# An edge-attention stage: rows rectified on VectorE, division on ScalarE, loads one step sooner

### What does this kernel compute?

```python
h = jnp.maximum(_layernorm(x), 0.0)          # rows that the second layer gets; x is x1 here
# second layer
h = _layernorm(h, ln1_g, ln1_b)              # of rectified rows, so two layernorms in a row
Q, K, V = (h @ WQ.T, h @ WK.T, h @ WV.T)
deg, coords = x[:, -4], x[:, -3:]            # of the rectified rows
s_concat = concatenate([(deg[dst] - deg[src])[:, None], coords[dst] - coords[src]], axis=-1)
xi = relu(Q[dst] + K[src] + s_concat @ WS.T)
logits = xi @ w_a
exp_s = exp(logits - max_per[dst])           # max and sum per dst
alpha = exp_s / (denom[dst] + 1e-09)
z = zeros_like(x).at[dst].add(alpha[:, None] * (V[src] + xi @ WE.T))
gate = sigmoid(deg[:, None] * w_g + b_g)
z = z * (1.0 + gate)
```

### What was edited?

- `centre_rows` on ScalarE (8 ACTIVATE per step, relu of row minus mean, in place) is gone. VectorE's new `rectify` takes the maximum of all 8 rows and their means in one instruction (128 x 1024 per step) into a new tile `U`. The mean is not subtracted: a layernorm that follows is the same for max(x, mean) as for max(x - mean, 0). The four last features, used unnormalised, get the mean subtracted in `scale`, and one small instruction more (`extras_scaled`).
- The division of the sum (128 x 512 per step on VectorE) becomes 4 ACTIVATE of 128 x 128 with a scale per partition on ScalarE (`divide`).
- `XX` holds 4 steps and not 8, since the rows of later stages lie in `U` (8 steps). The row carried to the next step is read from the slot before, and its copy (`carry_over`, 128 x 128) is gone.
- The fetches and loads into `XX` wait for `rectify` of the step 4 before and no longer for TensorE's transposes of the step 8 before. The lags of all later stages and of the table loads are one step smaller.

The core of the diff (names and counters that follow from it are left out):

```diff
-    K_CENTRE = R + 8
-    K_SCALE = 7
+    K_CENTRE = R + 9
+    K_SCALE = 8
-    K_MAIN = B + 4
-    K_CARRY = 1 + B
+    K_MAIN = B + 2
+    K_CARRY = B
...
-        back_row = sb("back_row", [EP, P])
-        XX = sb("XX", [EP, DEEP, R, P])
+        XX = sb("XX", [EP, SLOTS, R, P])
+        U = sb("U", [EP, DEEP, R, P])
...
             def load_old(st):
 
-                need(sp, tr_done, st.m - 7)
+                need(sp, centre_steps, (st.m - 4) * K_CENTRE + 1)
                 stand_alone(sp, loads_passed)
-                sp.dma_start(XX[:, st.wslot, B:R], rows_from[:, steps(st), :]).then_inc(old_in[st.wslot], 16)
+                need(sp, carry_steps, (st.m - 3) * K_CARRY + 1)
+                stand_alone(sp, loads_passed)
+                sp.dma_start(XX[:, st.slot, B:R], rows_from[:, steps(st), :]).then_inc(old_in[st.slot], 16)
...
-            run_steps(sp, NB, [(0, load_index), (3, load_old), (3, load_inner), (10, load_offset), (13, load_out), (15, store_state)], DEEP)
+            run_steps(sp, NB, [(0, load_index), (2, load_old), (2, load_inner), (9, load_offset), (12, load_out), (14, store_state)], DEEP)
...
             def fetch(st):
                 s = st.slot
                 pool.wait_ge(idx_in[s], 16 * (st.k + 1))
-                need(pool, tr_done, st.m - 7)
+                need(pool, centre_steps, (st.m - 4) * K_CENTRE + 1)
                 stand_alone(pool, passed)
                 for t in range(B):
-                    gather(pool, XX[:, st.wslot, t], k.x1_t, IB[:, s, t:t + 1], last_row).then_inc(gat[s], 16)
+                    gather(pool, XX[:, s, t], k.x1_t, IB[:, s, t:t + 1], last_row).then_inc(gat[s], 16)
 
             def write_rows(st):
                 pool.wait_ge(out_in[st.slot], 16 * (st.k + 1))
-                pool.wait_ge(main_steps, (st.m + 1) * K_MAIN)
+                pool.wait_ge(rows_ready, st.m + 1)
...
-            run_steps(pe, NB, [(9, logits), (7, turn), (8, project), (9, values)], DEEP)
+            run_steps(pe, NB, [(8, logits), (6, turn), (7, project), (8, values)], DEEP)
...
-            def centre_rows(st):
-
-                act.wait_ge(take_steps, (st.m + 1) * K_TAKE)
-                for i in range(R):
-                    last = act.activation(XX[:, st.wslot, i], XX[:, st.wslot, i], ACT.Relu, bias=nmean[:, st.wslot, i:i + 1])
-                last.then_inc(u_ready, 1)
-
...
+            def divide(st):
+
+                s = st.slot
+                act.wait_ge(main_steps, (st.m + 1) * K_MAIN)
+                need(act, rows_out[s], 16 * B * st.k)
+                for t in range(B):
+                    last = act.activation(O[:, s, t], ST[:, st.wslot, t, 0:C], ACT.Copy, scale=den[:, s, t:t + 1])
+                last.then_inc(divided, 1)
+
-            run_steps(act, NB, [(4, roots), (2, centre_rows), (6, scale_rows), (7, affine_rows), (10, exps), (8, relu_xi), (8, gate), (10, weigh)], DEEP)
+            run_steps(act, NB, [(3, roots), (5, scale_rows), (11, divide), (6, affine_rows), (9, exps), (7, relu_xi), (7, gate), (9, weigh)], DEEP)
...
-            def carry_over(st):
-                c = ck.at(st.m * K_CARRY, B)
-                c.sync()
-                c.put(v.tensor_tensor(back_row[:, :], XX[:, st.wslot, R - 1], XX[:, st.wslot, R - 1], ALU.max))
-                assert c.n == K_CARRY
...
+            def rectify(st):
+
+                v.wait_ge(take_steps, (st.m + 1) * K_TAKE)
+                need(v, tr_done, st.m - 7)
+                c = cc.at(st.m * K_CENTRE)
+                c.put(v.tensor_tensor(U[:, st.wslot], XX[:, st.slot], mean[:, st.wslot].unsqueeze(2).to_broadcast([EP, R, P]), ALU.max))
+                c.put(v.tensor_scalar(eps2[:, :], V[:, st.wslot, 0], EPS, None, ALU.mult))
...
-                c.put(v.tensor_tensor(g4[:, st.wslot], XX[:, st.wslot, :, P - 4:P], r1.unsqueeze(2).to_broadcast([EP, R, 4]), ALU.mult))
+                c.put(v.tensor_tensor(g4[:, st.wslot], U[:, st.wslot, :, P - 4:P], mean[:, st.wslot].unsqueeze(2).to_broadcast([EP, R, 4]), ALU.subtract))
+
+            def extras_scaled(st):
+                r1 = Y[:, st.wslot, 0:R]
+                c = cs.at(st.m * K_SCALE, 5)
+                c.sync()
+                c.put(v.tensor_tensor(g4[:, st.wslot], g4[:, st.wslot], r1.unsqueeze(2).to_broadcast([EP, R, 4]), ALU.mult))
...
-            def divided(st):
-                s = st.slot
-                need(v, rows_out[s], 16 * B * st.k)
-                c = cm.at(st.m * K_MAIN, B + 2)
-                c.sync()
-                c.put(v.tensor_tensor(O[:, s], ST[:, st.wslot, :, 0:C], den[:, s % 2].unsqueeze(2).to_broadcast([EP, B, C]), ALU.mult))
...
             def gated(st):
                 s = st.slot
+                v.wait_ge(divided, st.m + 1)
                 v.wait_ge(gate_ready, st.m + 1)
-                c = cm.at(st.m * K_MAIN, B + 3)
-                c.sync()
-                c.put(v.scalar_tensor_tensor(O[:, s], GE[:, st.wslot], 1.0, O[:, s], ALU.add, ALU.mult))
-                assert c.n == K_MAIN, c.n
-
-            run_steps(v, NB, [(10, args_head), (12, state(0)), (10, top(0)), (3, centre(0)), (12, state(1)), (10, top(1)), (3, centre(1)),
-                              (12, state(2)), (10, top(2)), (3, centre(2)), (12, state(3)), (10, top(3)), (3, centre(3)), (12, total), (10, args_out),
-                              (3, centre(4)), (12, inverse), (10, args_last), (3, centre(5)), (12, divided), (1, carry(0)), (3, centre(6)), (12, gated),
-                              (1, carry(1)), (3, centre(7)), (5, polish(0)), (1, carry(2)), (3, centre_sums), (5, polish(1)), (1, carry(3)),
-                              (3, centre_mean), (5, polish(2)), (1, take(0)), (3, centre_spread), (1, carry_over), (5, scale), (1, take(1)),
-                              (3, centre_variance), (1, take(2)), (5, extras), (1, take(3)), (1, take(4)), (1, take(5)), (1, take(6)), (1, take(7)),
+                v.scalar_tensor_tensor(O[:, s], GE[:, st.wslot], 1.0, O[:, s], ALU.add, ALU.mult).then_inc(rows_ready, 1)
+
+            run_steps(v, NB, [(9, args_head), (2, rectify), (11, state(0)), (9, top(0)), (2, centre(0)), (11, state(1)), (9, top(1)), (2, centre(1)),
+                              (11, state(2)), (9, top(2)), (2, centre(2)), (11, state(3)), (9, top(3)), (2, centre(3)), (11, total), (9, args_out),
+                              (2, centre(4)), (11, inverse), (9, args_last), (2, centre(5)), (1, carry(0)), (2, centre(6)), (12, gated),
+                              (1, carry(1)), (2, centre(7)), (4, polish(0)), (1, carry(2)), (2, centre_sums), (4, polish(1)), (1, carry(3)),
+                              (2, centre_mean), (4, polish(2)), (1, take(0)), (2, centre_spread), (4, scale), (1, take(1)),
+                              (2, centre_variance), (1, take(2)), (4, extras_scaled), (1, take(3)), (4, extras), (1, take(4)), (1, take(5)), (1, take(6)), (1, take(7)),
                               (1, take_moments)], DEEP, loop=False)
```

More of the change, by code:

```diff
@@ L1158, in edge_attention @@
         eps2 = sb("eps2", [EP, R])
-        nmean, nmr = sb("nmean", [EP, DEEP, R]), sb("nmr", [EP, DEEP, R])
+        mean, nmr = sb("mean", [EP, DEEP, R]), sb("nmr", [EP, DEEP, R])
         g4 = sb("g4", [EP, DEEP, R, 4])
@@ L1172, in edge_attention @@
         F = sb("F", [EP, HS])
-        den = sb("den", [EP, 2, B])
+        den = sb("den", [EP, SLOTS, B])
         O = sb("O", [EP, SLOTS, B, P])
@@ L1179, in edge_attention @@
         idx_in, out_in, offset_in, inner_in = (ring(n) for n in ("idx_in", "out_in", "offset_in", "inner_in"))
-        old_in, st_out = ring("old_in", DEEP), ring("st_out", DEEP)
+        old_in, st_out = ring("old_in"), ring("st_out", DEEP)
         (tr_done, hT_ready, mm_done, xi_ready, v_done, lg_done, exp_done, take_steps, centre_steps, roots_ready, logs, gate_steps, scale_steps, args_steps, main_steps,
-         carry_steps, init, join_out, gj_arg, gj_steps, gj_exp, passed, loads_passed, u_ready, h_ready, gate_done, gate_ready, weighed, head_clear, head_in, carry_passed) = (
+         carry_steps, init, join_out, gj_arg, gj_steps, gj_exp, passed, loads_passed, h_ready, gate_done, gate_ready, weighed, divided, rows_ready, head_clear, head_in, carry_passed) = (
             sem(n) for n in ("tr_done", "hT_ready", "mm_done", "xi_ready", "v_done", "lg_done", "exp_done", "take_steps", "centre_steps", "roots_ready", "logs", "gate_steps",
                              "scale_steps", "args_steps", "main_steps", "carry_steps", "init", "join_out", "gj_arg", "gj_steps", "gj_exp", "passed",
-                             "loads_passed", "u_ready", "h_ready", "gate_done", "gate_ready", "weighed", "head_clear", "head_in", "carry_passed"))
+                             "loads_passed", "h_ready", "gate_done", "gate_ready", "weighed", "divided", "rows_ready", "head_clear", "head_in", "carry_passed"))
         rows_from = k.dst_rows[1].rearrange("(p t) f -> p t f", t=T)
@@ L1288, in turn @@
                     for t in range(B):
```

(60 more changed lines are left out.)

### What did one profiled run look like?

The page is one execution under the profiler, slowest core; times in us unless marked ns, Lnnn a source line. Parts: engine busy times, 40 slices in busy tenths (PEclk is TensorE's granted clock), DMA queues, the critical chain, the costliest instruction groups (busy, mean ns, idle before and its releaser), DMA issues. The chain is left out here.

```text
span 6230.3 us, 112811 instructions
## 1 busy us (share of the span) xinstructions
PE 5227.2 (84%) x24185; PEld 3418.6 (55%) x24185; DVE 5162.5 (83%) x22411; ACT 3447.8 (55%) x8453; POOL 3345.0 (54%) x3183
## 2 busy tenths in 40 slices
PE   4999979999996999999578888886999999999400
PEld 2555556666664888888456665663444444444200
DVE  5999947777775888888688888877999999999676
ACT  3666656666663333333199999993555555555200
POOL 1222267777772777777567777763444444444100
PEclk8999989999997888888688888898999999999755
DMA  5999967766663444444233333322322323223699
GB/s 204 369 364 364 368 187 219 217 214 213 210 213 104 141 144 141 138 142 141 88 83 90 88 89 86 89 70 84 101 98 99 101 97 101 98 100 101 225 401 392
DMA packets 781599, 1055.02 MB, mean 169 GB/s; under 512 B 230869, under 2 KB 387196, under 8 KB 781260
## 3 DMA queue, kind: packets, MB, share of 16 engines
q1 hardware_dynamic: 670956, 835.86, 39.8%
q0 software_dynamic: 82080, 164.62, 9.5%
q10 hardware_dynamic: 28224, 51.39, 2.2%
HBM read 494.48 MB, written 573.46 MB: 171 GB/s over the span
## 5 line engine op out<-in xcount | busy, mean ns | idle before, releaser
L1745 PE MATMUL f_pH<-f_hT,F1T 128*128 128x512 f32 x1568 | 706.5, 593 | 0.0
L1751 PE MATMUL f_pF<-f_GT,F2T 128*128 128x512 f32 x1568 | 705.3, 592 | 0.0
L1666 POOL TENSOR_TENSOR f_r<-f_vu,half 128x4 f32<-128x4 f32 x196 | 199.3, 1017 | 758.1 <-DVE f_vu L95 758.1
L507 ACT ACTIVATE g_signs<-g_pF,g_FB 128x392 f32<-128x392 f32 x784 | 454.0, 586 | 254.5 <-PE g_pF L469 250.5
L1778 ACT ACTIVATE f_GT<-f_pH,fb 128x512 f32<-128x512 f32 x784 | 539.0, 687 | 100.8 <-PE f_pH L1745 97.7
L225 POOL DMA_INDIRECT e_XX<-tab_x,e_IB x392 | 432.5, 1103 | 160.8 <-issue 132.3
L2293 POOL TENSOR_TENSOR rstd<-vpe,half 128x4 f32<-128x4 f32 x196 | 204.6, 1044 | 564.5 <-DVE vpe L95 564.5
L1270 POOL DMA_INDIRECT tab_z<-e_O,e_OB x392 | 402.0, 1025 | 150.0 <-issue 147.9
L849 POOL DMA_INDIRECT tab_x<-g_O,g_OB x392 | 408.7, 1043 | 136.5 <-issue 132.0
L1783 ACT ACTIVATE f_fT<-f_pF,c_ffn_b 128x512 f32<-128x512 f32 x196 | 134.8, 688 | 627.5 <-PE f_pF L1751 627.5
L225 POOL DMA_INDIRECT g_XS<-tab_xx,g_IB x392 | 402.1, 1026 | 142.7 <-issue 122.1
(11 more groups left out here) (476 smaller groups left out, 16069.8 us busy)
## 6 DMA issues: line engine op xcount, KB each, us to landing
tab_xx<-X SPq DMA_DIRECT2D x196, 512.0 KB, 4.8
tab_st<-g_ST SPq DMA_DIRECT2D x196, 272.0 KB, 3.1
X<-in_x SPq DMA_DIRECT2D x196, 256.0 KB, 4.6
tab_h<-H1N SPq DMA_DIRECT2D x196, 256.0 KB, 4.6
tab_x<-X SPq DMA_DIRECT2D x196, 256.0 KB, 4.8
tab_z<-g_zero SPq DMA_DIRECT2D x98, 512.0 KB
f_X<-tab_x SPq DMA_DIRECT2D x196, 256.0 KB, 2.7
f_Z<-tab_z SPq DMA_DIRECT2D x196, 256.0 KB, 3.0
```

The source lines that it names most:

```text
L507: act.activation(signs[:, i], pF[0:EP, 0:T], ACT.Sign, bias=FB[:, st.wslot, t, 2 + i:3 + i], scale=-1.0, accum_out=raw[:, st.slot, t, i:i ...
L1745: nc.tensor.matmul(pH[c][:, :], k.F1T[:, c], hT[:, st.slot % 2], start=True, stop=True).then_inc(up_done, 1)
L1751: last = nc.tensor.matmul(pF[:, :], k.F2T[:, c], GT[:, st.slot % 2, c], start=c == 0, stop=c == 3)
```

### How long did it take before?

| what | value |
|---|---|
| median of 3 runs | 6237.34 us |
| the profiled execution | 6232.09 us, of which the span 6230.3 us |
| busy over the span | PE 84%, DVE 83%, ACT 55%, POOL 54% |
| the edge stage | about 3140 to 4180 us of the span |
| one gather of source rows in it (L225, to e_XX), mean of 392 | 1103 ns |
| one scattered write in it (L1270, tab_z), mean of 392 | 1025 ns |
| one gather in the two stages before (L225, to g_XS and g_XD), means of 392 each | 1026 to 1053 ns |

### Did it help?

About level: a run takes 0.19% more time than it did.

The changed kernel took 6244.62 us (median of 20 runs, 6235.83 to 6251.17), the kernel before 6231.89 us (median of 20 runs): ratio 1.0019, 95% interval 1.0013 to 1.0025. It is slower by 0.19% (the medians are 12.7 us apart), where 34 us less was forecast, and outside the forecast range. One run of the kernel before was slow, at 9505.65 us; it counts in the median and not in the ratio.

The account below looks back on a forecast made before the run. GpSimd was to bind the edge stage at 10.7 to 10.9 us a step, taking 0.25 to 0.45 us off each of 98 steps, about 34 us: likeliest 6203 us, between 6165 and 6229.

Parts of the forecast that it names:

- what the two engines save: Edge stage: ScalarE falls from 11.0 to 9.4 us a step, VectorE comes to 10.2 to 10.5 us.
- GpSimd is next: Edge stage: GpSimd, with 8 indirect DMAs and gaps at 11.05 us a step, then binds at 10.7 to 10.9 us.
- The step that failed: Edge stage: GpSimd's indirect DMAs shrink from 1.075 to 1.04 us each, making a step 10.8 us with the gap.
- its strongest way to the other side: Edge stage: wide maximum slows GpSimd, or shorter ring delays gathers; step 11.35 us, time 6257 us; slower outcomes 0.05.
- The ring of rows: Edge stage: gathers wait for rectified rows in the shorter ring; step 11.35 us, time 6257 us; slower outcomes 0.05.
- The sooner loads: Edge stage: loads issued sooner were to add only slack; no size given.

### Why was the prediction wrong?

**The right part: what the two engines save.** The forecast took ScalarE from 11.0 us a step to 9.4 and VectorE to 10.2 to 10.5. ScalarE came to 128.8 / 13.0 = 9.9 us a step. The 0.5 us between lie in the forecast's way of counting: it took 8 times the mean of one centring instruction (8 x 385 ns = 3.1 us), but neighbours overlap in the records, and the group's busy time was 172.5 us for 71 steps, 2.4 us each, so 0.7 us less was saved. The division's four instructions, counted in the same way, gave 0.2 us back: they were busy for 88.1 / 70 = 1.3 us a step (1.5 forecast). In the first 200 us of the stage, while gathered rows were in stock, VectorE ran full at 10.1 to 10.3 us a step. The wide maximum took 1.225 us (at most 1.35 forecast).

**Also right: GpSimd is next.** It was named as the engine that would bind, with 8 indirect DMAs a step and a gap of 0.30 us before each. With a one-input instruction in place of the maximum, and so without the main hold described below, it does so at 10.67 us a step (forecast 10.7 to 10.9), and the kernel takes 6169.1 us.

**The step that failed: that GpSimd's instructions would shrink from 1.075 us to 1.04.** The forecast reasoned that the same instructions take 1.03 to 1.05 us in earlier stages. But they grew to a mean of 1.15 us: the writes went from 1.03 to 1.01, the gathers from 1.12 to 1.29. The main cause of the slower kernel is this: GpSimd's indirect DMA, when it starts while VectorE is inside an instruction that reads two tiles from SBUF, does not get on until about the end of that instruction. The new maximum of 128 x 1024 is such an instruction and lasts 1.225 us, as long as a whole indirect DMA, and from 3300 to 4100 us the first gather of 65 of 69 steps started inside it, with a mean of 1.80 us and not 1.04. One that started at 3913.21, with the maximum ending at 3913.98, took 1.68 us. GpSimd, already nearly full, then needed 11.62 us a step where the kernel before took 11.23. With a single-input instruction of the same width and length (1219 ns) in its place, and the maximum left out, gathers had a mean of 1.03 us and the kernel took 6169.1 us, a ratio of 0.9903 to the kernel before; with the same maximum in 8 single-input pieces 6201.7 us, ratio 0.9956.

The forecast had the slowing of GpSimd by the wide maximum as its strongest way to the other side, with a step of 11.35 us and 6257 us, but gave all slower outcomes a chance of 0.05. It never asked what made the excess over 1.04 us that was to go away. The kernel before already had long GpSimd instructions (nearly all others took about 1.0 us). Laid beside VectorE in order of time, 52 of its 570 indirect DMAs between 3300 and 4100 us turn out to begin inside VectorE's 128 x 512 gated product and to take 1.57 us on average, and the change kept that product.

The Trainium skill, page "SBUF — State Buffer", section "Who interferes with whom", says that a VectorE instruction with two SBUF inputs contends with a GpSimd instruction that reads SBUF, and that the order of issue decides who blocks. The traces agree for GpSimd's side: 1.29 us a gather against two inputs, 1.03 against one. For VectorE's side no run shows a hold: in the changed kernel the maximum took 1.23 us whether or not an indirect DMA was under way when it began. By that rule the wide maximum would have been a suspect before the run, though not a sure one, since the same section also notes that a probe saw `tensor_tensor` not stall a DMA; here it did, with 1.80 us for the first gathers.

**Why it cost so much: the phase was locked.** GpSimd starts an instruction every 1.3 us, so a maximum of 1.225 us could cost anything from nothing to nearly its whole length (with the maximum at another place, gathers took from 1.04 to 2.08 us). VectorE had become faster than GpSimd and waited in each step for the last gathered rows (81 us of waits in 800), then ran a fixed sequence to the next maximum, while GpSimd ran four writes in that time. That ties the two engines together (their phase is locked): the first gather met the maximum at the same point again and again, where 0.6 to 0.9 us were lost. With the same instructions and the maximum 0.39 us later in VectorE's list, the first gather mostly started just before it and went unheld (one that started 0.23 us before took 1.11 us), and the kernel took 6193.6 us, ratio 0.9942. With the division alone back on VectorE, which makes that engine busier, it no longer waited for gathers, the phase was another, one write lost 0.37 us, and the kernel took 6208.4 us, ratio 0.9965. So the division's move, a true saving of 0.67 us of VectorE's time, cost time here, because it let VectorE run into that lock.

**The ring of rows was not it.** The forecast's other way to the slow side, gathers waiting for rows to come free in the shorter ring, did not happen: with the ring 8 steps long again the kernel took 6241.7 us, ratio 1.0021, and gathers 1.27 us. The sooner loads were not undone by themselves, so their share is not shown; in the traces no wait of the changed kernel points at them.

**Why only 13 us.** 0.39 us a step over 98 steps would be 38 us, but that holds only for the middle of the stage. GpSimd's groups over all 98 steps, kernel before (the first two) and changed kernel, with count | busy us, mean ns | idle us before:

```profile
L225 POOL DMA_INDIRECT e_XX<-tab_x,e_IB x392 | 432.5, 1103 | 160.8 <-issue 132.3
L1270 POOL DMA_INDIRECT tab_z<-e_O,e_OB x392 | 402.0, 1025 | 150.0 <-issue 147.9
L225 POOL DMA_INDIRECT e_XX<-tab_x,e_IB x392 | 485.6, 1239 | 132.2 <-issue 127.8
L1272 POOL DMA_INDIRECT tab_z<-e_O,e_OB x392 | 401.7, 1025 | 140.8 <-issue 122.8
```

The instructions became longer by 53 us in all, and the idle time before them shorter by 38 us. That leaves 15 us, and the two profiled executions are 6245.2 - 6230.3 = 14.9 us apart. In the kernel before GpSimd had waited for others, and most of the hold only took the place of such waits. About half of those that went lay between 3300 and 4100 us, and nearly all the rest after 4100 us, where the last writes had come at the pace of the other engines (gaps of up to 6.2 us).

### What carries over to other kernels?

Before work is moved to VectorE in a kernel whose GpSimd issues indirect DMAs near its limit, list which VectorE instructions read two tiles from SBUF and how long each is, and lay them beside GpSimd's starts in order of time. Prefer narrow instructions with a scalar per partition as the second operand, even at more VectorE time (here 0.45 us a step more, and the kernel 0.6% shorter, by the ratios 0.9956 and 1.0019), or place the wide one so that no start falls inside it. When two engines are both nearly full, a saving on one can lock its phase to the other's, so measure each half of a change alone.

### What did the runs show of the hardware?

- Three kinds of VectorE instruction with two tiles from SBUF held an indirect DMA that started inside them: the maximum of 128 x 1024 (1.80 us for the first gathers), the gated product of 128 x 512 (1.57 us), and in the kernel before the division of 128 x 512 (9 starts, mean 1.45 us). A one-input reduction of 128 x 1024 did not: 74 starts, mean 1.03 us.
- Against the wide maximum the hold is mostly what is left of it, less 0.11 to 0.13 us: with 0.77 us left a gather took 1.68 us and not 1.04; with 0.48 us left (a write started at 3904.97, the maximum ended at 4.23 + 1.22 = 5.45 past 3900) it took 1.35 and not 0.98. Against the gated product of 128 x 512 it was mostly 0.06 to 0.14 us more than what was left: a write that started at 3803.37, 0.56 us before the product ended, took 1.68 and not 0.98. Why the two differ is open.
- Instructions already under way were not held: a gather started at 3802.07, a two-input instruction of 0.67 us began at 3802.26, and the gather took 0.99 us. In the same kernel 67 gathers were under way when the two-input division began, and their mean was 1.00 us.
- A maximum of 128 x 1024 with two inputs and a reduction of one input of that width take the same time, 1225 and 1219 ns; 8 pieces of 128 x 128 have a mean of 299 ns each in the records but were busy for 125.9 us in 75 steps, 1.68 us for the 8, since neighbours overlap. A sum over short instructions goes by busy time, not by count times mean.
- GpSimd's gap of 0.30 us before each indirect DMA was the same in every run, whatever the other engines did.
